# One order of TensorE's work for every group of four edge tiles: scatter, then the next third layer, then the rest

### What does this kernel compute?

```python
h = relu(layernorm(x))
s, v = h[:, :32] @ W_up_s * inv, einsum('nui,uw->nwi', h[:, 32:], W_up_v) * inv
m = silu(edge_feats @ A1 + b1); m = silu(m @ A2 + b2)
w0, w1, w2, w3 = split(m @ A3, 4)                  # four weights per channel and edge
ss, vs = s[src], v[src]                            # gather of the sender's row
mji = concat(ss*y_s*w0, (vs.y_v)/R3*w3, ss*y_v*w1, vs*y_s*w2)   # 256 numbers per edge
message = segment_sum(mji, dst) / 10
out = x + concat(message_s @ W_out_s, message_v @ W_out_v) * inv2
```

### Which lines change?

TensorE does the same for every quad p: `project(o-1)` if p is odd; if p is even the layer of the next block (`layer_1` at q = 0, `layer_2` at q = 2); `scatter(p)`; `layer_3(p+1)`; `turn(o-1)` if p is even; `pick_rows(p)`. ScalarE follows: it runs `silu_1` in the first oct of a block and `silu_2` in the second, each between `copy_sums` and `copy_turned`. Since the picks of an odd quad now come after its scatter, `copy_sums` of an oct that holds picks waits for them as well. Nothing is computed that was not, and no instruction but the wait is added.

```diff
                         cols = CH + F if picks and k < PICK_STEPS // 2 else CH
                         if cols > CH:
+                            act.wait_ge(pick_used, (j * PICKS + o // (RING // 2)) * PICK_STEPS + 2 * k + 2)
                             act.wait_ge(picked, (j * PICKS + o // (RING // 2)) * 2 + (1 if k == 2 else 0) + PICKED_CREDIT)
...
                             ahead = (j, b + 1) if b + 1 < BODY else (j + 1, 0)
-                            mlp = h == 0 and not (last and b + 1 >= LAST_BLOCKS)
                             before = not (first and o == 0)
                             if before:
                                 copy_sums(j, o - 1, not last)
-                            if mlp:
-                                silu_1(*ahead)
+                            if not (last and b + 1 >= LAST_BLOCKS):
+                                (silu_1 if h == 0 else silu_2)(*ahead)
                             if before:
                                 copy_turned(j, o - 1)
-                            if mlp:
-                                silu_2(*ahead)
...
                             if half == 1 and not (first and o == 0):
                                 project(j, o - 1)
-                            if q < 2 and not (last and b + 1 >= LAST_BLOCKS):
-                                (layer_1, layer_2)[q](*ahead)
-                            if half == 0 and not (first and o == 0):
-                                turn(j, o - 1)
-                            if half == 1 and not last and p % RING < PICK_STEPS:
-                                pick_rows(j, p)
+                            if half == 0 and not (last and b + 1 >= LAST_BLOCKS):
+                                (layer_1 if q == 0 else layer_2)(*ahead)
+                            scatter(j, p)
                             if p + 1 < (LAST_QUADS if last else QB):
                                 layer_3(j, p + 1)
                             elif not last:
                                 layer_3(j + 1, 0)
-                            scatter(j, p)
-                            if half == 0 and not last and p % RING < PICK_STEPS:
+                            if half == 0 and not (first and o == 0):
+                                turn(j, o - 1)
+                            if not last and p % RING < PICK_STEPS:
                                 pick_rows(j, p)
```

### Where does the old version spend its time?

The page is one execution under the profiler, slowest core; times in us unless marked ns, Lnnn a source line. Parts: engine busy times, 40 slices in busy tenths (PEclk is TensorE's granted clock), DMA queues, the critical chain, the costliest instruction groups (busy, mean ns, idle before and its releaser), DMA issues. The chain is left out here.

```text
span 1968.4 us, 69634 instructions
## 1 busy us (share of the span) xinstructions
PE 1656.6 (84%) x22862; PEld 1292.2 (66%) x22862; DVE 1330.6 (68%) x2623; ACT 395.7 (20%) x640; POOL 1425.4 (72%) x1558
## 2 busy tenths in 40 slices
PE   5888888879887888888888888888889878888895
PEld 3676667667666676676766766766667667666674
DVE  4777667676676676766765766667657666676675
ACT  4212211212121121121211211112112111111111
POOL 4777777777777777777777777777777777777771
PEclk9899889888898898888988988889889889898898
DMA  8222222222222222222222222222222222222222
GB/s 242 62 66 63 69 66 64 67 67 64 63 70 61 66 64 68 66 64 63 71 60 66 63 66 66 61 61 71 58 66 61 65 67 60 62 70 59 65 63 88
DMA packets 127197, 136.87 MB, mean 70 GB/s; under 512 B 74780, under 2 KB 96853, under 8 KB 126679
## 3 DMA queue, kind: packets, MB, share of 16 engines
q0 software_dynamic: 48096, 97.92, 19.8%
q1 hardware_dynamic: 78134, 33.75, 6.9%
q10 hardware_dynamic: 576, 0.05, 0.0%
HBM read 125.14 MB, written 6.43 MB: 67 GB/s over the span
## 5 line engine op out<-in xcount | busy, mean ns | idle before, releaser
L626 POOL DMA_INDIRECT rows<-node_table,src_in x1491 | 1408.4, 945 | 487.9 <-issue 439.0
L911 PEld LDWEIGHTS pss<-tab_sb,x_sb 128*128 128x128 f32 x4704 | 606.0, 209 | 94.9 <-issue 85.3
L911 PE MATMUL pss<-tab_sb,x_sb 128*128 128x128 f32 x4704 | 655.7, 298 | 0.0
L775 DVE TENSOR_TENSOR msgs<-rows,psw 128x256 f32<-128x256 f32 x392 | 164.2, 419 | 403.1 <-PE psw L878 353.7
L878 PE MATMUL psw<-a_bd,h 64*128 64x128 f32 x3136 | 305.9, 317 | 83.3 <-DVE msgs L777 70.2
L777 DVE TENSOR_TENSOR msgs<-rows,psw 128x768 f32<-128x768 f32 x392 | 371.0, 946 | 0.0
L750 DVE TENSOR_TENSOR x_sb<-picks_in,psx 128x1024 f32<-128x1024 int32 (+1 forms) x294 | 362.7, 1235 | 0.0
L878 PEld LDWEIGHTS psw<-a_bd,h 64*128 64x128 f32 x3136 | 226.8, 203 | 157.8 <-issue 83.3
L899 PE MATMUL pss<-msgs,onehot 128*32 128x64 f32 (+1 forms) x12544 | 324.3, 249 | 0.1
L899 PEld LDWEIGHTS pss<-msgs,onehot 128*32 128x32 f32 x12544 | 255.5, 117 | 54.3 <-issue 11.0
L795 DVE TENSOR_TENSOR xT_sb<-xT_sb,psx 128x32 f32 x784 | 146.0, 186 | 192.7 <-PE psx L930 104.5
(11 more groups left out here) (67 smaller groups left out, 344.8 us busy)
## 6 DMA issues: line engine op xcount, KB each, us to landing
rows<-node_table SPq DMA_DIRECT2D x3072, 0.5 KB
rows<-node_table,src_in POOLq DMA_INDIRECT x1491
ef_in<-in_efT SPq DMA_DIRECT2D x100, 96.0 KB
picks_in<-in_picks SPq DMA_DIRECT2D x50, 64.0 KB
attr_in<-in_attr SPq DMA_DIRECT2D x100, 32.0 KB
xT_sb<-in_xT SPq DMA_DIRECT2D x7, 448.0 KB, 8.2
x_sb<-in_x SPq DMA_DIRECT2D x7, 448.0 KB, 8.0
out_T<-xT_sb SPq DMA_DIRECT2D x1, 3136.0 KB, 8.8
```

The lines of the kernel that those rows point to most:

```text
L626: pool.indirect_dma_start(out=rows[:, quad_slot(p) + t, :], out_offset=None, in_=table, in_offset=bass.IndirectOffsetOnAxis(ap=src_in[:, b ...
L775: dve.tensor_tensor(m[:, :, :, 0, :], g[:, :, 0, :].unsqueeze(2).broadcast_to([P, QT, 2, MUL]), w[:, :, :, 0, :], ALU.mult)
L911: last = nc.tensor.matmul(pss[:, o % 2, CH:CH + F], pick[:, t, :], tab_sb[:, t, :], start=False, stop=(r % 2 == 1 and t == PICK_BLOCKS[r + ...
```

### What were the times without the change?

| | |
|---|---|
| median of 3 runs | 1971.02 us (1969.69 to 1971.21) |
| profiled execution, its own time | 1970.24 us |
| its span | 1968.4 us |
| mean granted TensorE clock | 0.89 |
| TensorE matmul / weight load busy | 1656.6 us (84%) / 1292.2 us |
| VectorE busy | 1330.6 us (68%) |
| ScalarE busy | 395.7 us (20%) |
| GpSimd busy | 1425.4 us (72%) |
| DMA engines, mean busy share | about 0.2 in the main part |

### What did the forecast say?

TensorE and VectorE's loop of waits bounds at 78.46 us a pass; summed by quads it falls to 75, below GpSimd's 76.2. Last messages 1912.7 plus 14.7 give span 1927.4; with 1.84 and 0.8 more, 1930 us (own range 1925 to 1940).

### Did it help?

New time over old: 0.9827, so faster.

| | before | after |
|---|---|---|
| median | 1970.36 us (1969.02 to 1971.21, 4 runs) | 1936.25 us (1934.82 to 1937.37, 4 runs) |
| ratio | | 0.9827, 95% interval 0.981 to 0.9844 |
| profiled execution, its span | 1970.24, 1968.4 us | 1935.65, 1933.9 us |
| mean granted TensorE clock | 0.89 | 0.881 |

What follows compares the result with a forecast made beforehand.

Steps and rivals of the forecast that it cites:

- GpSimd's pace and last gather: Gathers every 1.249 us, 61 a pass, so at least 76.2 us a pass; the last gather starts at 1904.9 us.
- 5 us to spare, of which a pass of 76.2 takes 2.2: SyncE's loads of a pass end at 1294.4, the messages of quad 15 at 1299.6, so SyncE was held to have room.
- Rival 1: Gain stays partly within the loop through handover lags or longer half clock: passes of 77 us, time 1937; chance 0.17.
- From there to the end of the span nothing changes: After the last messages, forecast to end at 1912.7, the old 14.7 us were kept, giving a span of 1927.4.
- (a): TensorE's waits before `turn` go: 3.7 us a pass for the copies of sums, 0.9 for window sums; nothing late next.
- (b): Splitting the double run of picks spares VectorE's 2.08 us wait at quad 14; worth little by itself.
- (c): Third layer comes one scatter later after the messages, 0.7 us at full clock; hidden except at quads 8 and 16.
- (d): `turn` after quads 8 and 16 moves out of idle time: 0.35 us, about 0.7 at half clock.
- (e): `layer_2` moves from q = 1 to q = 2, both in stretches that TensorE bounds: costs nothing.
- I leave the falls: TensorE's clock falls after light quads kept as before: 2.0 us in the pair behind, 2.3 behind the loop's turn.
- Rival 3: One more clock fall per half pass costs 7 us a pass: 82 us, 2054 in all; 0.15 together with another rival.
- Rival 2: Pass length doesn't move, held by the alternation of clock and light quads: 1970 us; chance 0.08.

Runs made afterwards that it cites:

- experiment 4: Both kernels with one gather less per quad and half of the single-row loads from the second pass on: old order 1970.05 us, new order 1819.34 us.
- experiment 1: Changed kernel with the edge-feature loads of each block issued by ScalarE instead of SyncE: 1932.3 us, ratio 0.9805 to the kernel before.
- experiment 5: Old kernel with each half of the change by itself: `turn` moved behind third layer and scatter 1964.0 us; picks of odd quads moved behind their scatter 1942.21 us.
- the picks alone: Old kernel with only the picks of odd quads moved behind third layer and scatter, and `copy_sums` waiting for them: 1942.21 us, ratio 0.9852.
- `turn` alone: Old kernel with only `turn` moved from ahead of third layer and scatter to behind them: 1964.0 us, ratio 0.9953.
- relieved kernel: Changed kernel with one gather less per quad and half of the single-row loads from the second pass on: 1819.34 us, ratio 0.9228.
- experiment 6: Changed kernel with the third layer ahead of the scatter again: 1933.71 us; the same with fewer gathers and half of the row loads: 1800.61 us.
- experiment 7: Changed kernel with fewer gathers and half of the row loads, and `layer_2` and `silu_2` back at q = 1: 1822.22 us, ratio 0.9246.
- experiment 8: Changed kernel with fewer gathers and half of the row loads, plus eleven unused 128x128 matmuls per half pass in the light quads: 1783.02 us, ratio 0.905.

### Why was the prediction right, and where its steps were not?

**The bound of before: right.** Taking a quarter of GpSimd's work and half of SyncE's rows away from the old kernel did nothing (experiment 4). One reading beside it was wrong: the early pass of 75.8 us was not short by GpSimd's pace, since the relieved old order has one of 75.9 there too. Both have some 14 us at half clock where the later passes have 17.1.

**GpSimd's pace and last gather: right to 0.1 us** (1904.88), and with SyncE out of the way the last messages to 0.7 us (experiment 1).

**"5 us to spare, of which a pass of 76.2 takes 2.2": wrong, and it is the larger part, 4.4 us, of the 6.5 us that the span is off.** I read the time from SyncE's last load to the messages, 1294.4 to 1299.6, as idle. The loop's branch lies in it. In the changed kernel the branch is issued at 1734.91 and the next instruction at 1737.38, 2.5 us. Before, it was issued at 1294.54 and the next instruction at 1297.37, 2.8 us inside the 5 that no row of the prediction shows; the row to read was SyncE's own wait, 2.0 us a pass. A pass 2.2 us shorter doesn't fit, SyncE becomes the bound at 76.55, and 0.35 us a pass over some 20 passes end in a lag of 11 us behind the gather where the version without the SyncE bound has 3 to 4. Rival 1 had about this pass and this end (77 us, 1937), but by another mechanism. The sign that the messages stay within 8 us of their rows failed with it.

**"From there to the end of the span nothing changes": wrong by 2.1 us.** The last eight quads have no picks, and TensorE ends them at half clock in the new order (16.7 us for 14.7). The forecast has no term for it.

The Trainium skill, "Runtime: NRT & Kernel Launch", section "Instruction fetch mechanics", says that a taken branch to code outside the window held by the engine must fetch it first. The traces agree with it: with 460 recorded instructions in its loop SyncE needs 2.4 to 3.1 us from the branch to the next instruction, with 444 (experiment 1) 2.4 to 2.8, and with 266 (experiment 4) 0.25 to 0.32, while the rest of the turn is the same. TensorE, with a loop of some 1960, stands 2.5 to 4.2 us before the first layer of a pass; no run here has a shorter loop for it. Where between 266 and 444 the cost sets in, no run shows.

**(a) "turn stalls, 3.7 and 0.9 us a pass: nothing is late next": wrong as a step.** The stall goes, and alone it is worth nothing at equal clock: the third layer's wait for the messages takes it over (experiment 5). TensorE still has to wait for VectorE's messages, and these end no earlier.

**(b) "The double run of picks is worth little by itself": wrong.** It was most of the change: 29 us of the 34 by itself. With the picks spread, the third layers of quads 2, 6, 10 and 14 come some 2 us earlier for VectorE (experiment 5). `turn` still stands 83 us then. What its move adds to the spread picks isn't shown apart, since SyncE holds the changed kernel and no relieved run has the picks alone. The three waits of TensorE that belong to the loop come to 183 us before (91.6 + 21.6 + 70.2), 164 with `turn` alone, 148 with the picks alone, and 67 with both in the relieved kernel.

**(c) Third layer behind the scatter: right in sign, too dear.** 0.3 to 0.4 us a pass (experiment 6), not 1.4 with (d); its cost in the last eight quads, 6.5 us in the relieved kernel, I did not see. **(e) `layer_2`: right,** nothing (experiment 7).

**"I leave the falls": wrong.** There are two in a pass as forecast, but in the relieved kernel they take 10 us instead of 17. Of the 6.8 us that the loop's pace gained (78.5 to 71.7), some 3.2 are clock and 3.6 order; this is an estimate by the rate of experiment 5. In the changed kernel as it is none of the clock part is seen: held by SyncE, TensorE idles more, and half clock takes 17.8 us on average.

**Rival 3, slower by the clock:** not seen as a loss. A third fall did come now and then: the kernel of experiment 1 has 57 falls in the run instead of 50, and five of them come among quads 11 to 13, which are heavy. But each of the five lasts 3.4 us, half clock still takes only 12.8 us a pass there, and GpSimd's pace covers it. **Rival 2** had one true thing: pass lengths of one and the same kernel go up and down with the falls (`turn` alone). That the loop needs 75 us, which made the forecast look narrow by 1.2 us, was wrong by 3.3; since two other engines hold the pass at 76.2 and 76.5, this error couldn't show. The total came out near because it never hung on my sum, only on the sum being below GpSimd's bound.

What stays open: why the falls are shorter in the new order. The place of `layer_2` isn't it, and scatter or third layer first isn't either.

### What carries over to other kernels?

After a bound is removed, price a round of every queue by itself, the one that only issues loads too, with its loop turn and its register loads in it, and try a shorter loop body, since the turn of SyncE's went from 2.7 to 0.25 us with it; an idle gap before a wait isn't spare time until the engine's own wait says how long it stood. A stall taken out of a loop of two engines moves to the loop's next wait unless the other engine's step comes earlier as well. And a bound that comes right can cover a sum that is wrong: only relieving the bound shows what the change was worth (here 151 us, of which 34 are seen).

### What did the runs show of the hardware?

- The turn of a hardware loop costs SyncE 2.4 to 3.1 us with 460 recorded instructions in the loop, and 0.25 to 0.32 us with 266. GpSimd (95) and ScalarE (81) need some 0.2 us for theirs in the changed kernel.
- TensorE stands 2.5 to 4.2 us at the turn, and another 0.7 us on average a little later, here after the second matmul of the new pass's first scatter (timeline of the changed kernel):

```profile
1737.66 2.08 PE L847 MATMUL ps_mlp<-ef_in,a_bd 16*128 16x512 f32 x4 [3.10 <-issue]
1739.66 0.63 PE L897 MATMUL pss<-msgs,onehot 128*32 128x128 f32 x2
1741.22 1.29 PE L897 MATMUL pss<-msgs,onehot 128*32 128x128 f32 x30 [0.93 <-issue]
```

- A 0.5 KB row load costs SyncE 0.42 us (13.41 us for 32, 28.92 for 64 with one longer gap), and in the passes that wait for it such a row is used 1.2 to 1.9 us after its issue has ended. Small loads of edge data take 0.33 to 0.39 us, but now and then 0.9 to 1.75.
- One kernel, one run, two lengths of pass: 78.5 and 75.3 us, with 17.1 and 10.2 us at half clock (`turn` alone). A microsecond at half clock costs such a loop some 0.46 us; the same line through the passes of experiment 8 gives 0.48, and of the relieved kernel of experiment 6 0.45.
- Eleven needless matmuls per half pass made a kernel faster by 2% (1819.34 to 1783.02 us); its mean granted clock went from 0.919 to 0.957.
